# One seven-block product over x and mem together in a fused cross-attention gate

## What was changed

x and the memory context become one matrix of 2 x 2 blocks, [X0 Y0; X1 Y1], a row of blocks for each batch (X: x, Y: memory context, each 256 rows by 1024), and the gate weights one of 2 x 2 blocks [B11 B12; B21 B22], each 1024 x 512. The whole gate product is now seven block products of 1024 depth. M1 (X0 B11) and M7 (S3 T3, S3 = X0 - X1) run between the attention's stages, the other five behind them. B11 is loaded three times, B12 and B22 twice, x^T of batch 1 twice. T3 = B22 - B12 and T1 = B12 - B11 are made by negating a block in place on ScalarE and adding the other with an accumulating DMA of GpSimd's queue. Low parts are waited for by halves of a block. M5 and M3 have their second row tile cut into two products of 256 columns (before, only M2). Addresses in SBUF and PSUM banks are laid out anew.

TensorE, cut to its order:

```diff
-            over_x(0, 0)
+            product("X0", "B11", 0, bank(U_BANK[0]), WHOLE, True, (b11_low, 1, 2))
             scores(0)
             turn_proj(1)
-            over_x(0, 1)
+            product("X0", "B11", 1, bank(U_BANK[1]), WHOLE, True)
             turn_probs(0)
             scores(1)
             memory(0)
             turn_probs(1)
-            over_x(0, 2)
+            pe.wait_ge(low_of, low_done("S3"))
+            product("S3", "T3", 0, bank(V_BANK[0]), WHOLE, True, lows_of("T3"))
             turn_mem(0)
             memory(1)
             pe.wait_ge(memt_copied, 4)
-            over_x(0, 3)
+            product("S3", "T3", 1, bank(V_BANK[1]), WHOLE, True)
             turn_mem(1)
-            for n in range(NT):
-                pe.wait_ge(memt_copied, 5 + n)
-                over_x(1, n)
-            (seven products of depth 512, M1, M6, M7, M4, M5, M3, M2)
+            pe.wait_ge(low_of, low_done("Y0"))
+            for i in range(2):
+                pe.wait_ge(memt_copied, 5 + i)
+                product("Y0", "B21", i, bank(C11_BANK[i]), WHOLE, True, lows_of("B21"))
+            pe.wait_ge(low_of, low_done("S2"))
+            for i in range(2):
+                pe.wait_ge(m1_taken, i + 1)
+                product("S2", "T2", i, bank(U_BANK[i]), WHOLE, False)
+            pe.wait_ge(low_of, low_done("Y1"))
+            for i in range(2):
+                pe.wait_ge(p21_added, i + 1)
+                product("Y1", "T4", i, bank(V_BANK[i]), WHOLE, False, lows_of("T4"))
...
+            product("S1", "T1", 0, bank(C12_BANK[0]), WHOLE, False, lows_of("T1"))
+            pe.wait_ge(bias_added, 3)
+            for c in range(2):
+                product("S1", "T1", 1, psum[:, C12_BANK[1 + c], 0:256], QUARTER[c], False)
...
+            product("S4", "B22", 0, bank(C12_BANK[0]), WHOLE, False, lows_of("B22"))
+            for c in range(2):
+                pe.wait_ge(u4_taken, 2 + c)
+                product("S4", "B22", 1, psum[:, C12_BANK[1 + c], 0:256], QUARTER[c], False)
```

VectorE's queue after the change, from the second scores to the first signal `p21_added`:

```diff
+            low_b("T3", 0)
             maxima(1)
             probs(1)
+            t2_sum(1)
+            low_b("T3", 1)
+            mp_cut(1)
             at_cut(1)
+            dve.wait_ge(s_mm, 2)
+            for q in range(2):
+                dve.wait_ge(b21_in[q], DMA)
+                sum_of(f"T4.{q}", b_raw["T4"][q], b_raw["B21"][q], b_raw["T2"][q], ALU.subtract)
+            for q in range(2):
+                low_b("B21", q)
+            for i in range(2):
+                nc.vector.tensor_tensor(G11[:, i, :], bank(U_BANK[i]), bias[:, HALF[0]], ALU.add).then_inc(m1_taken, 1)
+            low_a("Y0")
+            for q in range(2):
+                low_b("T2", q)
...
+            (S2 = Y1 - S3 in two halves)
+            sum_of("S4", a_raw["S4"], a_raw["Y0"], a_raw["S2"], ALU.subtract)
+            low_a("S2")
+            sum_of("S1", a_raw["S1"], a_raw["S1"], a_raw["Y1"], ALU.add)
+            low_a("Y1")
+            low_b("T4", 0)
+            c11(0)
+            low_b("T4", 1)
+            c11(1)
+            low_a("S1")
+            low_a("S4")
+            gate_mem(0)
+            add_x(0)
+            after_u2(0)
+            gate_mem(1)
+            add_x(1)
+            after_u2(1)
...
+            def after_u2(i):
+                dve.wait_ge(product_mm, product_done("M6", i))
+                nc.vector.tensor_tensor(P21[:, i, :], bank(U_BANK[i]), bias[:, HALF[0]], ALU.add).then_inc(u2_taken, 1)
+                dve.wait_ge(m7_copied, i + 1)
+                dve.wait_ge(u2_taken, i + 1)
+                nc.vector.tensor_tensor(bank(V_BANK[i]), bank(V_BANK[i]), P21[:, i, :], ALU.add).then_inc(p21_added, 1)
...
```

GpSimd's and ScalarE's part in T3 and T1:

```diff
+            for q in range(2):
+                pool.wait_ge(b12_negated, q + 1)
+                pool.dma_start(b_raw["T3"][q][:, :, :], g2[2 + q], accum_op=ALU.add).then_inc(t3_in[q], DMA)
+            for q in range(2):
+                pool.wait_ge(b11_negated, q + 1)
+                pool.dma_start(b_raw["T1"][q][:, :, :], g1[2 + q], accum_op=ALU.add).then_inc(t1_in[q], DMA)
...
+            def negate(block, q, signal):
+                nc.scalar.activation(block[q][:, :, :], block[q][:, :, :], ACT.Copy, scale=-1.0).then_inc(signal, 1)
```

More of the change, by code:

```diff
@@ L56, in cut_at @@
                     at(f"{name}_h", shape, F32R, high_kb))
[L58 to L61, removed]
+        ROWS_OF, QUAD, PAIR = [PART, KD, N], [PART, 4, BANK], [PART, NB, BANK]
         wt_raw, wt_l, wt_h = cut_at("wt", [PART, KE, D], 96, 112)
@@ new lines, in build @@
+        A_AT = {"X0": (64, 184, 80), "X1": (72, 72, 88), "S3": (176, 112, 120), "Y0": (80, 88, 192), "S2": (176, 176, 152),
+                "Y1": (112, 112, 120), "S1": (168, 168, 16), "S4": (80, 80, 88)}
+        a_raw = {name: at(f"{name}_raw", ROWS_OF, F32, kb[0]) for name, kb in A_AT.items()}
+        a_l = {name: at(f"{name}_l", ROWS_OF, F32R, kb[1]) for name, kb in A_AT.items()}
+        a_h = {name: at(f"{name}_h", ROWS_OF, F32R, kb[2]) for name, kb in A_AT.items()}
+        B_AT = {"B11": (0, 8, 16, 24), "T3": (32, 40, 48, 56), "B21": (0, 8, 16, 24), "T2": (96, 104, 144, 160),
+                "T4": (128, 136, 32, 40), "T1": (48, 56, 144, 160), "B22": (0, 8, 96, 104)}
@@ new lines, in build @@
+        b_raw = {name: [at(f"{name}_{q}_raw", QUAD, F32, kb[q]) for q in range(2)] for name, kb in B_AT.items()}
+        b_l = {name: [at(f"{name}_{q}_l", QUAD, F32R, kb[q]) for q in range(2)] for name, kb in B_AT.items()}
+        b_h = {name: [at(f"{name}_{q}_h", QUAD, F32R, kb[2 + q]) for q in range(2)] for name, kb in B_AT.items()}
+        mem = at("mem", [PART, NT, D], F32, 64)
+        prob = at("prob", [PART, NT, M], F32, 192)
+        at_h, at_l = at("at_h", [PART, MB, N], F32R, 196), at("at_l", [PART, MB, N], F32R, 198)
@@ L88, in build @@
+        row = [at(f"row{n}", [PART, D], F32, kb) for n, kb in enumerate((192, 196, 176, 180))]
+        G11, P12, P21, P22 = (at(name, PAIR, F32, kb) for name, kb in
+                              (("G11", 184), ("P12", 188), ("P21", 24), ("P22", 28)))
         norm = at("norm", [PART, D], F32, 200)
@@ L96, in build @@
         minus_half, eps = stat[:, 36:37], stat[:, 37:38]
-        X_BANK = [[4, 5, 6, 7], [1, 0, 2, 3]]
-        U_BANK, V_BANK, C11_BANK = [6, 7], [0, 1], [4, 5, 2]
+        U_BANK, V_BANK, C11_BANK, C12_BANK = [4, 5], [6, 7], [1, 0], [4, 5, 1]
         QUARTER = [slice(0, 256), slice(256, BANK)]
[L105 to L109, removed]
+        PRODUCTS = {"M1": 2, "M7": 2, "M2": 2, "M6": 2, "M4": 2, "M5": 3, "M3": 3}
+        HIGHS = ["S3", "T3.0", "T3.1", "B21.0", "B21.1", "T2.0", "T2.1", "Y0", "S2", "Y1", "T4.0", "T4.1", "S1", "S4",
+                 "T1.0", "T1.1", "B22.0", "B22.1"]
+        LOWS = ["S3", "T3.0", "T3.1", "B21.0", "B21.1", "Y0", "T2.0", "T2.1", "S2", "Y1", "T4.0", "T4.1", "S1", "S4",
+                "T1.0", "T1.1", "B22.0", "B22.1"]
+        SUMS = ["S3", "T2.0", "T2.1", "T4.0", "T4.1", "S2.0", "S2.1", "S4", "S1"]
         def product_done(name, i):
-            return 2 * PRODUCTS.index(name) + i + 1
+            names = list(PRODUCTS)
+            return sum(PRODUCTS[other] for other in names[:names.index(name)]) + i + 1
         def high_done(name):
@@ L152, in build @@
         wt0_in = [sem(f"wt0_{h}_in") for h in range(2)]
-        a_in = [sem(f"a{q}_in") for q in range(4)]
-        g1_in, g2_in = [sem(f"g1{i}_in") for i in range(4)], [sem(f"g2{i}_in") for i in range(4)]
+        x_in, x1_again_in = [sem(f"x{q}_in") for q in range(4)], sem("x1_again_in")
+        b11_in, b12_in = [sem(f"b11_{q}_in") for q in range(2)], [sem(f"b12_{q}_in") for q in range(2)]
+        b11_for_t2_in, b11_for_t1_in = ([sem(f"b11_for_{t}_{q}_in") for q in range(2)] for t in ("t2", "t1"))
+        b21_in, b22_in = [sem(f"b21_{q}_in") for q in range(2)], [sem(f"b22_{q}_in") for q in range(2)]
+        t3_in, t1_in = [sem(f"t3_{q}_in") for q in range(2)], [sem(f"t1_{q}_in") for q in range(2)]
         row_in = [sem(f"row{n}_in") for n in range(NT)]
@@ L194, in _ @@
             for q in range(2):
[L195 to L201, removed]
+                sp.dma_start(a_raw["X0"][:, 4 * q:4 * q + 4, :], xt[q]).then_inc(x_in[q], DMA)
+            for q in range(2):
+                sp.dma_start(b_raw["B11"][q][:, :, :], g1[q]).then_inc(b11_in[q], DMA)
+            for q in range(2):
+                sp.dma_start(a_raw["X1"][:, 4 * q:4 * q + 4, :], xt[2 + q]).then_inc(x_in[2 + q], DMA)
+            for q in range(2):
+                sp.dma_start(b_raw["T3"][q][:, :, :], g1[2 + q]).then_inc(b12_in[q], DMA)
             sp.dma_start(bias[:, :], b_gate.rearrange("(a d) -> a d", a=1).to_broadcast((PART, D))
@@ L319, in _ @@
                 copy(mp_raw[:, n, HALF[0]], bank(2 * n)).then_inc(mp_even_copied, 1)
-            g1_cut(1)
+            b11_cut(1)
             for j in range(4):
                 mpt_cut(0, j)
[L323 to L326, removed]
+            for q in range(2):
```

(230 more changed lines are left out.)

242 lines of the change are left out of this document (114 added, 128 removed).

## The program it belongs to

```python
memory_proj = einsum('bme,de->bmd', memory, W_mem)                # (16,256,512) x (1024,512)
scores = einsum('bnd,bmd->bnm', hidden, memory_proj) / sqrt(D)    # hidden: (16,256,1024)
attn = softmax(scores)
memory_context = einsum('bnm,bmd->bnd', attn, memory_proj)
gate_input = concatenate([hidden, memory_context], axis=-1)       # 2048 deep
gate = sigmoid(einsum('bnf,df->bnd', gate_input, W_gate) + b_gate)
fused = hidden + gate * memory_context
out = fused * rsqrt(mean(fused**2) + 1e-6) * norm_w
```

## The kernel as it stood

| | |
|---|---|
| time, median of 3 | 153.28 us |
| the profiled execution's own time | 154.14 us |
| its span, slowest of 8 cores | 152.4 us |
| spans of the 8 cores | 148.6 to 152.4 us |
| TensorE busy | 137.0 us, 684 matmuls |
| VectorE busy | 105.3 us, 114 instructions |
| ScalarE busy | 73.8 us |
| read from HBM | 16.78 MB |

### Profiler output for the unedited kernel

One profiled execution on the slowest core, in us unless ns is written; L12 is line 12 of the kernel. 1 busy time (PEld: TensorE's weight loads), 2 busy tenths in 40 slices (PEclk: granted clock), 3 DMA queues, 4 the chain that ended last, 5 costly groups with the idle time before them and its releaser, 6 DMA issues.

```text
span 152.4 us, 1725 instructions; the slowest of 8 cores (148.6 to 152.4 us)
## 1 busy us (share of the span) xinstructions
PE 137.0 (90%) x684; PEld 116.4 (76%) x684; DVE 105.3 (69%) x114; ACT 73.8 (48%) x101; POOL 6.5 (4%) x19
## 2 busy tenths in 40 slices
PE   0099999999999999999999999999999999999900
PEld 0077888888999899888888888888888888888900
DVE  0075856249946972779555899980896996799971
ACT  3145652379907562523774943810992304345560
POOL 1000000000000000000000000000000000014250
PEclk9999999999999999999999999999999999999975
DMA  3899999999995000000000000000396000004315
GB/s 74 215 333 292 344 327 315 360 313 255 331 338 228 0 0 0 2 0 6 0 0 0 0 0 4 0 0 0 77 357 254 0 4 0 0 0 138 138 63 212
DMA packets 4759, 18.97 MB, mean 124 GB/s; under 512 B 528, under 2 KB 528, under 8 KB 3728
## 3 DMA queue, kind: packets, MB, share of 16 engines
q1 hardware_dynamic: 4464, 18.35, 36.1%
q10 hardware_dynamic: 288, 0.52, 1.7%
HBM read 16.78 MB, written 2.10 MB: 124 GB/s over the span
## 4 chain that ended last, share of the span: by engine, by line
PE 88%; DMA 4%; DVE 2%; POOL 1%; ACT 1%; issue 1%; DVEq 0%; POOLq 0%
PE psum L661 83%; PE psum L716 5%; DMA wt_raw<-in_wt 4%; PE psum L746 1%; POOL stat L246 1%; DVE row L574 0%; ACT G L390 0%; DVE G L563 0%; DVE row L569 0%; DVEq L43 0%; POOL stat L250 0%; ACT G L385 0%; POOLq L43 0%; DVE wt_h L434 0%; DVEq L573 0%
## 5 line engine op out<-in xcount | busy, mean ns | idle before, releaser
L661 PE MATMUL psum<-g_h,a_h 128*128 128x512 f32 x64 | 25.3, 395 | 0.0
L661 PE MATMUL psum<-g_h,a_l 128*128 128x512 f32 x64 | 25.0, 390 | 0.0
L661 PE MATMUL psum<-g_l,a_h 128*128 128x512 f32 x64 | 24.9, 389 | 0.0
L661 PE MATMUL psum<-wt_h,ct_h 128*128 128x512 f32 x32 | 13.1, 453 | 7.9 <-DVE wt_h L434 7.9
L661 PEld LDWEIGHTS psum<-wt_h,ct_h 128*128 128x128 f32 x32 | 7.0, 222 | 9.4 <-ACT ct_h L258 7.9
L661 PEld LDWEIGHTS psum<-g_h,a_l 128*128 128x128 f32 x64 | 12.0, 188 | 2.6
L661 PEld LDWEIGHTS psum<-g_h,a_h 128*128 128x128 f32 x64 | 12.0, 188 | 2.4
L661 PEld LDWEIGHTS psum<-g_l,a_h 128*128 128x128 f32 x64 | 12.0, 188 | 2.3
L258 ACT ACTIVATE T_h<-T_raw 128x2048 fp32r<-128x2048 f32 x4 | 7.6, 1921 | 10.2 <-PE psum L661 10.2
L661 PE MATMUL psum<-wt_h,ct_l 128*128 128x512 f32 x32 | 12.4, 430 | 0.0
L429 DVE TENSOR_TENSOR g_l<-g_raw,g_h 128x2048 fp32r<-128x2048 f32 x4 | 9.1, 2287 | 3.6 <-ACT g_h L258 3.6
(11 more groups left out here) (108 smaller groups left out, 299.6 us busy)
## 6 DMA issues: line engine op xcount, KB each, us to landing
g_raw<-in_g SPq DMA_DIRECT2D x4, 1024.0 KB, 19.8
B_raw<-in_g SPq DMA_DIRECT2D x3, 1024.0 KB, 11.0
a_raw<-in_xt SPq DMA_DIRECT2D x4, 512.0 KB, 15.5
row<-in_x SPq DMA_DIRECT2D x4, 512.0 KB, 7.1
wt_raw<-in_wt SPq DMA_DIRECT2D x3, 512.0 KB, 10.7
ct_raw<-in_ct SPq DMA_DIRECT2D x4, 256.0 KB, 7.7
T_raw<-in_g SPq DMA_DIRECT2D x1, 1024.0 KB, 13.2
out<-row SPq DMA_DIRECT2D x2, 512.0 KB, 3.3
```

The lines of the kernel that those rows point to most:

```text
L661: return nc.tensor.matmul(tile, a, m, start=start, stop=stop, skip_group_check=True)
```

## Measured

Change in run time: +1.4%.

| | before | after |
|---|---|---|
| time, median | 153.69 us (4 runs) | 155.87 us (4 runs, 155.45 to 155.94) |
| span, slowest core | 152.4 us | 154.2 us |
| TensorE, start of the first to start of the last matmul | 136.7 us | 139.0 us |
| TensorE busy | 137.0 us | 134.6 us |
| VectorE busy | 105.3 us | 116.4 us |

The ratio after to before is 1.0135, interval 1.0089 to 1.0181: 1.35% slower. Some executions in the comparisons further down were disturbed by a low clock of a whole die and are left out of the medians, which leaves two for the last kernel and one for the first, so these two carry no interval.

A forecast was written before the change was run, and what follows sets the result against it. TensorE was taken to bound the kernel before, with VectorE's queue full from the second softmax on. 153.3 - 5.5 + 0.4 + 5.3 + 2.2 = 155.7 us, range 152.8 to 158.2.

The forecast's parts named there:

- the other outcome that the prediction named: VectorE's queue keeps ahead of TensorE, no stop, whole saving stands: 148.2 us; faster by over 1% was given 0.12.
- 24 matmuls of 512 columns less: Gate product on TensorE: 336 matmuls instead of 360, 5.5 us less.
- two products in 256-column halves instead of one: Gate product on TensorE: cutting two products instead of one into halves gives back about 0.4 us.
- TensorE arrives at the wait: Before Y1 T4: after 192 matmuls and transposes from 59.1 us, TensorE arrives at 106.7 us.
- VectorE's signal: First p21_added, needed for Y1 T4: 111.3 us without any gap, about 112 us with small waits.
- the stop: TensorE stands for 5.3 us before Y1 T4, which eats the whole saving.
- half clock behind it: TensorE behind the stop: lowered clock costs 2.2 us, set beside 2.8 us lost after the idle start.
- The length of VectorE's queue: From second softmax to first p21_added: low parts, sums, S2's halves and short operations, 48.5 us.
- small waits on ScalarE: In VectorE's queue before the first p21_added: they move the signal from 111.3 to about 112 us.
- The loads: Re-loads and two accumulating DMAs run while queues were idle; they add time only if they land late.
- later VectorE has room: VectorE after the stop before Y1 T4: it has room later; no further cost was counted.
- The tail in the changed kernel itself: End of the kernel: the tail is built as before, no time added.

The follow-up runs named there:

- the last kernel: Sigmoids of units 2 and 3 ahead of B22's copies, unit 3's gating ahead of its low parts, against the kernel with both drains ahead: 148.43 and 148.70 us.
- the first: Only VectorE's order changed against the changed kernel: first drain behind S2 T2 ahead of S1's and S4's low parts and first gating pair: 153.03 us, one execution.

## Afterwards

### Why the prediction was right, and where it was off

**The main cause.** The change takes 24 of 360 matmuls of the gate product away, and lost 2.2 us all the same (155.87 us against 153.69 us, ratio 1.0135), since TensorE stood still for 4.8 us in front of the product Y1 T4 and then ran 2.4 us behind full speed, at half clock. It waited for VectorE to drain the bank behind S2 T2; that drain was queued behind the low parts of S1 and S4 and a gating pair. With nothing but the order on VectorE and ScalarE changed, so that drains and sigmoids no longer stand behind work that is not yet wanted, the same instructions took 148.4 and 148.7 us, where the kernel before took 153.3 to 154.5 us on the same chip. That is also the time of the other outcome that the prediction named, a VectorE that keeps ahead of TensorE (148.2 us): the saving was there, and the order hid it.

**The sum, term by term**, predicted and then measured in the slowest core's trace:

| | predicted | measured |
|---|---|---|
| 24 matmuls of 512 columns less | -5.5 us | -5.4 us (24 x 0.227) |
| two products in 256-column halves instead of one | +0.4 us | +0.5 us (the rest of the sum; 48 matmuls 0.12 us apart in place of 24 make 0.3 of it) |
| TensorE arrives at the wait | 106.7 us | 106.4 us |
| VectorE's signal | about 112 us | 111.1 us |
| the stop | +5.3 us | +4.8 us |
| half clock behind it | +2.2 us | +2.4 us |
| in all | +2.4 us | +2.2 us (136.7 to 139.0 us from first to last matmul; the median time rose by 2.2 us too) |

**The length of VectorE's queue** was counted as 48.5 us from the second softmax to the signal; it took 111.06 - 62.55 = 48.5 us. The Trainium skill, VectorE: DVE Perf Modes, section on the TRN2 errata, gives 2291 ns for a float32 tensor_tensor over 2048 elements; the trace agrees, with 2285 ns. What a full queue pays is the time from start to start, 2.20 us for a low part, and that is what was counted. What was off by 0.9 us is what stood around the count: 0.7 us of small waits on ScalarE were added, and there were none, and the second softmax ended at 62.55 us and not at 62.8.

**The clock** was put at 2.2 us from the cold start of the kernel, where 16 matmuls lose 2.8 us. It was 2.4 us in the slowest core. No step was given that leads from 2.8 to 2.2 us, and behind the same stop of 4.8 us the other seven cores lost 1.6 to 2.2 us, so how close this term came is in part luck. That it is a cost of the idling, and not of the loads that run there, was only argued in the prediction; with the stop filled by 20 matmuls that nobody reads, the clock stayed at 1.00, and the way from first to last matmul fell by 2.2 us. The half-speed matmuls start 0.43 us apart. By the Trainium skill, TensorE: Matmul & The Clock Gate, section "Wait — 56ns, not 53.3ns?", that is 512 columns at 1.2 GHz (426.7 ns), and the trace agrees; at 2.4 GHz the section has 215.7 ns, and here it is 227 ns, so the measurement decides.

**The loads** were said to cost nothing unless they land late. In the changed kernel this holds: VectorE has no idle time from the second softmax to the signal, and its 2048-wide operations take 2285 ns in both kernels with 26.2 MB read instead of 16.8.

**The step that does not carry: "later VectorE has room", from which no later wait was counted.** In the changed kernel none came, but only thanks to the stop. With the first drain moved ahead, TensorE stopped again, with 1.7 to 5.4 us of idle time from core to core, in front of the last product S4 B22, and the time was 1.0057 of before instead of the 148.8 us that it takes without a further wait. VectorE did have room, 5 us of idle time, but it spent it waiting for a sigmoid queued behind B22's copies, which waited for their load (landed at 118.5 and 121.1 us). With the drain for that product ahead too TensorE never stopped for long (132.5 us from first to last matmul), but the tail grew from 7.7 to 10.5 us, 152.5 us in all. Only with the sigmoids ahead of B22's copies did the whole saving show: 148.6 us against 154.2 us for the kernel before on the same chip. The tail in the changed kernel itself was as predicted, 7.5 us against 7.7 us.

**What stays open.** The second stop differs between cores and between two profiles of one kernel. It follows the landing of B22 in all 16 traces of cores (the drain starts 10.7 us behind the start of the second copy each time), but an earlier load of B22 was not tried. Why the same stop costs one core 2.8 us of clock and another nothing is not shown. That the extra 11 us of VectorE's work would be a bound in itself at a still faster TensorE was not tried either.

### What to carry to other kernels

A trade of TensorE work for VectorE work is to be priced at the next signal that VectorE owes TensorE: sum VectorE's queue in program order up to that signal, compare with TensorE's arrival there, and add up to 2 or 3 us of half clock for a stop of several microseconds. When a bank is drained for the next accumulation, the drain goes ahead of every operand that is wanted later. After each such repair the next wait in line has to be looked for in the trace, on ScalarE too: a copy that waits for a load holds up the sigmoid behind it.

### What the runs showed of the hardware

The granted clock did not fall in every stop. With the first drain moved ahead, one core stopped in front of S4 B22 for 1.9 us and ran on at 0.23 us per matmul; the timeline of that core:

```profile
125.47 0.28 PE L706 MATMUL psum<-T_h,S_l 128*128 128x256 f32 x1
127.47 0.47 PE L706 MATMUL psum<-B_h,S_h 128*128 128x512 f32 x1 [1.72 <-issue]
127.78 0.40 PE L706 MATMUL psum<-B_l,S_h 128*128 128x512 f32 x1
128.01 0.39 PE L706 MATMUL psum<-B_h,S_l 128*128 128x512 f32 x1
```

In the same execution a core that stopped for 2.4 us kept the clock too, and those that stopped for 2.7 to 3.8 us lost 1.5 to 1.7 us each to half clock. The length of the stop alone does not set this second cost: in the changed kernel the stop is 4.8 us in all 8 cores, and they lost 1.6 to 2.4 us; with one gating pair moved behind the drain it is 3.4 to 3.6 us in all 8, and they lost 1.4 to 2.8 us, but for one that lost nothing.

The accumulating loads of GpSimd's queue moved 4.19 MB in 13.5% of the 16 DMA engines' span, the main queue's plain transfers, the stores of the result among them, 23.60 MB in 45.6%: 3.2% against 1.9% per MB, 1.7 times the engine time for the same bytes. Their packets differ in size as well (7.3 KB against 4.4 KB on average), and no run takes the two apart. The profile's table of queues after the change:

```profile
q1 hardware_dynamic: 5328, 23.60, 45.6%
q0 software_dynamic: 576, 4.19, 13.5%
```
